# Slots of the next group loaded one at a time in the walk of the second edge layer

**Profiler page.** How to read it: one execution, slowest core, us unless ns; L and a number is a source line. 1 busy time by engine, 2 the same in 40 slices (tenths; PEclk the granted TensorE clock), 3 DMA queues, 4 the chain that set the end, 5 groups by cost and what they waited for, 6 DMA issues and landing times. The chain is left out here.

```text
span 2565.8 us, 53578 instructions
## 1 busy us (share of the span) xinstructions
PE 1911.9 (75%) x9897; PEld 1415.4 (55%) x9926; DVE 1822.5 (71%) x7368; ACT 1291.5 (50%) x4815; POOL 1423.9 (55%) x1409
## 2 busy tenths in 40 slices
PE   4436788784599898898998246676676667769998
PEld 3324555553366666666666234444444444449998
DVE  6687788886799888888898035555555555657787
ACT  1101222221388887788788355555543333008888
POOL 1088777788056565555567688888875543001111
PEclk7567666676699888888898555666767776675555
DMA  6845555555345555555564323444443333239998
GB/s 240 335 80 108 110 119 114 108 108 70 97 141 172 155 158 161 152 160 160 155 171 141 75 65 91 95 102 109 106 114 97 94 97 85 71 100 281 305 307 274
DMA packets 331229, 364.59 MB, mean 142 GB/s; under 512 B 96585, under 2 KB 238231, under 8 KB 329191
## 3 DMA queue, kind: packets, MB, share of 16 engines
q1 hardware_dynamic: 224151, 259.96, 33.8%
q0 software_dynamic: 52928, 63.19, 12.7%
q10 hardware_dynamic: 53904, 39.21, 5.0%
HBM read 205.02 MB, written 157.16 MB: 141 GB/s over the span
## 5 line engine op out<-in xcount | busy, mean ns | idle before, releaser
L1349 POOL DMA_INDIRECT rec<-up_edge_s,up_put x392 | 411.3, 1049 | 341.1 <-issue 245.2
L1639 POOL DMA_INDIRECT l_raw<-node_msg,l_raw x392 | 406.5, 1037 | 112.9 <-issue 103.3
L1796 ACT ACTIVATE l_msgs<-l_raw,l_inv_len 128x193 f32<-128x193 f32 x392 | 146.5, 445 | 371.5 <-POOL l_inv_len L1647 149.9
L1746 PE MATMUL ps_b<-l_msgs,l_hots 128*128 x392 | 174.1, 542 | 205.4 <-DVE l_sums L1682 203.8
L409 POOL DMA_INDIRECT sum<-l_combined,l_put x144 | 250.9, 1743 | 56.2 <-issue 51.2
L398 POOL DMA_INDIRECT l_taken<-child_proj,l_take x148 | 164.4, 1111 | 157.1 <-DVE l_take L878 112.3
L1746 PEld LDWEIGHTS ps_b<-l_msgs,l_hots 128*128 128x128 f32 x392 | 88.8, 280 | 283.3 <-issue 282.8
L1682 DVE SCALAR_TENSOR_TENSOR l_sums<-l_sums,keep,ps_b 128x194 f32 x196 | 81.7, 417 | 200.5 <-issue 131.9
L1746 PE MATMUL ps_a<-l_msgs,l_hots 128*128 x392 | 154.3, 490 | 77.0 <-DVE l_hots L1672 46.1
L379 PE MATMUL ps_sum<-l_taken,l_marks 128*128 128x128 bf16 x1080 | 109.7, 293 | 129.8 <-DMA l_taken<-child_proj,l_take 129.8
L1947 PE MATMUL ps_sum<-we_s,out_edge_t 65*128 65x128 f32 x784 | 187.0, 417 | 0.0
(11 more groups left out here) (293 smaller groups left out, 5305.6 us busy)
## 6 DMA issues: line engine op xcount, KB each, us to landing
sum<-l_sums SPq DMA_DIRECT2D x98, 388.0 KB
out_s_s<-sum SPq DMA_DIRECT2D x98, 388.0 KB, 4.8
node_msg<-up_msg_s SPq DMA_DIRECT2D x98, 258.0 KB
sum<-zeros_big ACTq DMA_DIRECT2D x14, 1792.0 KB, 9.2
up_x_s<-in_x SPq DMA_DIRECT2D x98, 256.0 KB, 2.9
up_s_s<-sum SPq DMA_DIRECT2D x98, 256.0 KB
out<-out_res_s SPq DMA_DIRECT2D x98, 256.0 KB, 3.7
up_edge_s<-in_edges SPq DMA_DIRECT2D x98, 132.0 KB
```

Source lines behind the costliest of these rows:

```text
L1349: nc.gpsimd.indirect_dma_start(rec[:, :], bass.IndirectOffsetOnAxis(ap=put[:, u.c4, k:k + 1], axis=0), edge_s[:, u.c4, k * RW:(k + 1) * RW ...
L1639: nc.gpsimd.indirect_dma_start(raw[:, u.c, k, 0:TW], None, node_msg[:, :], bass.IndirectOffsetOnAxis(ap=raw[:, u.c, k, TW + EC:TW + EC + 1 ...
L1746: nc.tensor.matmul(step_banks[c % 4][:, 0:MW], hots[:, h % 2, c, :], msgs[:, bass.ds(slots[c], MW)], start=True, stop=True).then_inc(step_ ...
L1796: nc.scalar.activation(msgs[:, (u.c * G + k) * MW:(u.c * G + k) * MW + TW + EC], raw[:, u.c, k, 0:TW + EC], ACT.Copy, scale=inv_len[:, u.c ...
```

**Starting point.**

- time, median of 3 runs: 2550.21 us (2544.43 to 2552.18)
- the profiled execution: time, span: 2567.53 us, 2565.8 us
- TensorE, busy share of the span: 75%
- VectorE: 71%
- ScalarE: 50%
- GpSimd: 55%
- granted TensorE clock, mean: 0.708

**Computes.**

```python
row, col = (edge_index[0], edge_index[1])
msg = jnp.concatenate([x[row], edge_attr], axis=1)
msg = l2_normalize(msg, axis=1)
sums = jax.ops.segment_sum(msg, col, num_segments=n_nodes)
counts = jax.ops.segment_sum(jnp.ones((msg.shape[0],), dtype=msg.dtype), col, num_segments=n_nodes)
agg = sums / jnp.maximum(counts, 1.0)[:, None]
out = agg @ W.T + b
```

**Patch.** On VectorE, the loads for the group after are split: the count for the stores after step 1, the count for the tiles after step 2, four slots in one load between `hot` and step 3, and one slot each after the steps 3, 4, 5 and 6. On TensorE, one slot of the next group is loaded after each of the eight matmuls, in place of eight in one load after the fifth. What is computed stays the same.

```diff
--- before.py
+++ after.py
@@ -65,6 +65,7 @@
 RING = 16
 MSG_RING = 32
 KCOLS = 7
+BEHIND_HOT = 4
 assert STEPS % TURN == 0 and P * KCOLS >= STEPS and 2 * UNIT * HI == NP
 WIDE = 8
 RES = 4
@@ -1691,23 +1692,26 @@
                 def tiles_by(g):
                     return dve.value_load(tiles_due[0:1, bass.ds(g, 1)], min_val=1, max_val=TILES)
 
-                def plan(g, last=False):
+                def stores_by(g):
+                    return dve.value_load(stores_due[0:1, bass.ds(g, 1)], min_val=1, max_val=UNITS)
+
+                def some_slots(g, part):
                     _, slots = nc.values_load_multi_w_load_instructions(
-                        sum_slots[:, bass.ds(g, 1), :].rearrange("a g c -> a (g c)"),
+                        sum_slots[:, bass.ds(g, 1), part].rearrange("a g c -> a (g c)"),
                         engines=[mybir.EngineType.DVE], min_val=0, max_val=(RING - 1) * MW,
                         skip_runtime_bounds_check_because="a slot is a bucket's number modulo the ring")
-                    stores = dve.value_load(stores_due[0:1, bass.ds(g, 1)], min_val=1, max_val=UNITS)
-                    return slots, stores, None if last else tiles_by(g + 1)
+                    return list(slots)
 
                 fill(0, 0, tiles_by(0))
                 relate(0, 0)
                 hot(0, 0)
 
                 def turn(n, end=False):
-                    now = plan(n * ROUND)
+                    stores, tiles = stores_by(n * ROUND), tiles_by(n * ROUND + 1)
+                    slots = some_slots(n * ROUND, slice(0, HALF))
                     for h in range(ROUND):
-                        g, last = n * ROUND + h, end and h == ROUND - 1
-                        slots, stores, tiles = now
+                        g, last, more = n * ROUND + h, end and h == ROUND - 1, h + 1 < ROUND
+                        next_slots = []
                         dve.wait_ge(stored, stores)
                         dve.nop(nofuse=True)
                         for c in range(HALF):
@@ -1717,9 +1721,16 @@
                                 relate(g + 1, 1 - h % 2)
                             if c == 3 and not last:
                                 hot(g + 1, 1 - h % 2)
+                            if more and c == 3:
+                                next_slots += some_slots(g + 1, slice(0, BEHIND_HOT))
                             sum_step(g * HALF + c, c, slots[c])
-                            if c == 4 and h + 1 < ROUND:
-                                now = plan(g + 1, end and h + 2 == ROUND)
+                            if more and c == 1:
+                                stores = stores_by(g + 1)
+                            if more and c == 2 and not (end and h + 2 == ROUND):
+                                tiles = tiles_by(g + 1 + 1)
+                            if more and c > 2 and len(next_slots) < HALF:
+                                next_slots += some_slots(g + 1, slice(len(next_slots), len(next_slots) + 1))
+                        slots = next_slots
 
                 turn(0)
                 with dve.Fori(1, STEPS // TURN - 1) as n:
@@ -1728,17 +1739,17 @@
 
             @block.tensor
             def _(pe):
-                def plan(g):
+                def some_slots(g, part):
                     _, slots = nc.values_load_multi_w_load_instructions(
-                        msg_slots[:, bass.ds(g, 1), :].rearrange("a g c -> a (g c)"),
+                        msg_slots[:, bass.ds(g, 1), part].rearrange("a g c -> a (g c)"),
                         engines=[mybir.EngineType.PE], min_val=0, max_val=(MSG_RING - 1) * MW,
                         skip_runtime_bounds_check_because="a slot is a tile's number modulo the ring")
-                    return slots
+                    return list(slots)
 
                 def turn(n):
-                    now = plan(n * ROUND)
+                    slots = some_slots(n * ROUND, slice(0, HALF))
                     for h in range(ROUND):
-                        g, slots = n * ROUND + h, now
+                        g, next_slots = n * ROUND + h, []
                         pe.wait_ge(hot_ready, g + 1)
                         for c in range(HALF):
                             if due(g * HALF + c - 3):
@@ -1746,8 +1757,9 @@
                             nc.tensor.matmul(step_banks[c % 4][:, 0:MW], hots[:, h % 2, c, :],
                                              msgs[:, bass.ds(slots[c], MW)],
                                              start=True, stop=True).then_inc(step_done, 1)
-                            if c == 4 and h + 1 < ROUND:
-                                now = plan(g + 1)
+                            if h + 1 < ROUND:
+                                next_slots += some_slots(g + 1, slice(c, c + 1))
+                        slots = next_slots
 
                 turn(0)
                 with pe.Fori(1, STEPS // TURN) as n:
```

**Estimate beforehand.** VectorE was taken to pace the walk, GpSimd its first part. Per group 1.8 - 0.85 = 0.95 us, taken as 0.75 us for long loads; over about 80 of 98 groups 60 us go, giving 2490 us, range 2450 to 2548 us.

**After the run.** Change in run time: -1.1%.

The changed kernel takes 2525.76 us (median of 4 runs, 2522.27 to 2531.82) against 2551.19 us (4 runs) of the kernel before: ratio 0.9894, 95% interval 0.9864 to 0.9925. It is 25 us faster, inside the range given (2450 to 2548 us), but less than half of the 60 us that had been forecast. The profiled executions have spans of 2565.8 and 2526.0 us.

A forecast was written before the change was run, and what follows sets the result against it.

The forecast's parts named there:

- a hole in the walk of the second edge layer: VectorE, step 4 to 5 of each group: 2.44 us against 0.64 us, a hole of 1.8 us while registers load.
- only 0.85 us of the hole would come back elsewhere: VectorE's walk, per group: 0.85 us given back from the 1.8 us, leaving 0.95 us gained.
- each single slot needs about 0.45 us inside a step of 0.64 us: free: VectorE's one-slot loads in the walk: about 0.45 us each, hidden inside a 0.64 us step, costing nothing.
- the two counts: VectorE's loads of the store and tile counts: each holds back the next instruction's issue by about 0.4 us.
- Loads that run long: VectorE's walk: seven loads meet overlong ones (up to 983 and 1060 ns) more often than three; 0.95 becomes 0.75 us.
- About 80 groups: The walk: about 80 of its 98 groups are paced by VectorE, so 60 us go.
- The way to the other side: TensorE's load in every step stretches steps towards 1.05 us, groups to 8.5 us, time near 2575 us; slower: chance 0.10.

**Why the prediction was right about the side and wrong about the size.**

- **The main cause of the 25 us is a hole in the walk of the second edge layer that VectorE's sequencer made.** Before, it was 2.45 us from sum to sum between the sums 4 and 5 of each group of eight while ten values were loaded into its registers; after, that gap is 0.74 us. With VectorE's part of the change alone the ratio to the kernel before was 0.989, that of the full change is 0.9894, and with TensorE's part alone it was 0.9989 (0.9965 to 1.0012). The walk went from 823.2 to 800.6 us. The prediction named this hole and its size (1.8 us above a plain step of 0.64 us) rightly, and its fall is what the kernel gained. It then forecast that only 0.85 us of the hole would come back elsewhere, where 1.42 us did.
- **The step that failed: "each single slot needs about 0.45 us inside a step of 0.64 us: free".** The prediction put the four single loads at nothing because their chain is shorter than a step. The chain is 0.43 us long, near what was said, but it does not run beside all of the step. The sequencer has work of its own ahead of each sum: arithmetic on the step's number, the wait, the address of the operands, about 0.3 us from the end of the load to the start of the sum. 0.43 + 0.31 is 0.74 us, and so 0.10 us of each of three loads shows, 0.30 us per group; only the one that follows the build of the one-hot matrices is free. With all eight slots loaded at once behind the 1.22 us of that build, those steps fell back to 0.64 us and the kernel took 0.9778 of the time of the kernel before (0.9752 to 0.9803).
- **Mis-sized: the two counts (of stores and of tiles to wait for) at "about 0.4 us" each.** They cost 0.55 and 0.57 us, 1.12 us per group against the 0.85 us of the sum. The next instruction there had started 0.33 us after the sum ahead, so a chain of 0.70 us (the prediction said 0.75 us) had little to hide behind. 0.21 us of the chain is arithmetic on the value and the assertion of its bounds (0.190 and 0.023 us). Without the assertion the gaps fell by 0.28 and 0.29 us, and the kernel took 0.9752 of the time of the kernel before (0.9718 to 0.9786).
- **Loads that run long: as many as forecast, but less of it showed.** The prediction took 0.20 us per group off because seven loads meet a long one more often than three. In the 72 groups of the medians, 71 of 503 loads on VectorE took over 0.15 us more than the median of their kind, against 30 of 215 before, and what the loads took beyond those medians rose from 0.16 to 0.39 us per group. But the mean group exceeds the sum of its medians by 0.26 us, against 0.17 us before, so only 0.09 us more showed. 0.11 us of the 0.39 us fell to the two slot loads that run behind the one-hot build; that the build hid them is inferred, no run tried it.
- **The sum with these numbers:** 1.81 - 1.12 - 0.30 - 0.09 = 0.30 us per group, measured 0.32 us. Against the forecast of 0.75 us, 0.30 us are the single slots and 0.27 us the counts, and 0.11 us of the long loads go the other way. About 80 groups was a fair count: 84 groups gained 24.8 us together (675.8 to 651.0 us), and the first 14 gained nothing (147.4 and 149.7 us), because VectorE waited there for messages, 43.4 us before and 56.2 us after. 0.30 us times 84 is 25 us, where the prediction had 0.75 us times 80, 60 us.
- **The way to the other side did not come.** A load in each of TensorE's steps was feared to stretch them to 1.05 us. With TensorE's part of the change alone, plain steps stayed at 0.64 us and the walk at 824.7 us.

**What to carry to other kernels.**

In this kernel a load into a register hid only behind the part of an instruction in which the sequencer would have waited anyway. Before spreading loads, read from the trace when the sequencer's wait ends and what it still does from there to the next start, and put one wide load behind the one long instruction rather than several single ones behind short ones: eight values took 0.60 us in one load and would take 2.5 us in eight, by an estimate from the measured single load (8 x 0.308 us). Where the sequencer has no wait to spare, count the instructions that come with a load too: leaving out the bounds check of two loads saved 0.57 us per group here.

**What the runs showed of the hardware.**

- By the medians a load from SBUF on VectorE's sequencer takes 0.308 us for one value, 0.358 us for four and 0.604 us for eight (before: one and eight; after: one and four). The cost of a further value is not even: 0.017 us each up to four, 0.062 us each from four to eight, 0.042 us on average. The load starts 0.12 us after the start of the instruction ahead and does not wait for its end. The Trainium skill, Perfetto Trace Analysis, section "DVE / Act Engine Instruction", has it that the sequencer is free for the next instruction once it has pushed one into the engine's queue; this trace agrees for the load behind the sum. The Trainium skill, Runtime: NRT & Kernel Launch, section "Instruction fetch mechanics", gives about 200 ns per register for loads from HBM, even many at once; the loads here are from SBUF, and the measured 17 to 62 ns per further register is what counts for them.
- The wait of a sum for the one before it is an instruction of the sequencer here (EVENT_SEMAPHORE), whose record starts 0.037 us after that sum has ended; from there to the start of the next sum it was 0.19 us. No load ran in these 0.19 us in the steps read; the prediction had not reckoned with them.
- From the last sum of each 14 groups to the next sum it is 5.4 to 6.9 us four times and about 3 us or less (3.0, 2.7 us) at the first and the last of the six, in the trace before; after the change it is the same within 0.4 us. The difference is the loop: at those four the sequencer's COMPARE_BRANCH goes back to the loop's start, and no instruction is recorded for 2.72 to 4.14 us behind it (2.79 to 4.21 us after the change); where the loop is left, the next instruction follows after 0.04 us. The rest is three register loads of the next 14 groups and the arithmetic on them.
- Some loads of one value take 0.8 to 0.95 us in place of 0.31 us. What makes them long stays open.
